# Decoder layer on one core: a recurrence and a second norm moved within the tail, and rotated sums taken from PSUM

### Which function is being tuned?

```python
# attention: 16 heads of 128, window 64, x + (attention(rmsnorm(x)) @ wo.T + low rank)
Q = _lora_proj(h, wq, qA, qB, lora_scale)   # K, V alike: h @ Wb.T + h @ A.T @ Bm.T * scale
Q = _apply_rope(Q, cos, sin)                # x * cos + rotated * sin; K alike
attn = jax.nn.softmax(scores + mask[None, None], axis=-1)
return residual + out

# recurrence, one step of the scan over positions
ww = u + kt
q = jnp.maximum(pp, ww)
e1 = jnp.exp(pp - q)
e2 = jnp.exp(ww - q)
y_t = (e1 * aa + e2 * vt) / (e1 * bb + e2)
ww2 = pp + w
q2 = jnp.maximum(ww2, kt)
e1b = jnp.exp(ww2 - q2)
e2b = jnp.exp(kt - q2)
new_carry = (e1b * aa + e2b * vt, e1b * bb + e2b, q2)

# feed-forward: spline_reconstruct interpolates each weight from its control points
inter = jax.nn.silu(gate) * up
return jnp.einsum('bsi,hi->bsh', inter, down_w)

x = _layernorm(x + _L0_attn_ref(x, ...), axis=-1)
x = _layernorm(x + _L0_xattn_ref(8, 128, 256, L0_xattn_time_decay, L0_xattn_time_first, x, ctx_2048), axis=-1)
x = _layernorm(x + _L0_ffn_ref(x, L0_ffn_gate_cp, L0_ffn_up_cp, L0_ffn_down_cp), axis=-1)
```

### What does the change do?

- The ring block of a query or key projection is multiplied by the cosine in place, and both rotated sums read that PSUM bank on VectorE; GpSimd's sum of the keys is gone. The bank is held until the sum, not until the cosine.
- The recurrence forms one difference (key minus running maximum) in place of two, and the four exponentials take their offsets as activation biases. For group 1 the scans read the keys straight from PSUM, without ScalarE's copy.
- The steps of group 0's recurrence are placed elsewhere within units 21 to 30; units 30 and 31 are written out.
- In the tail, group 1's transposes for the recurrence stand before `gate_up(3)`, `y_to_tokens(1)` before `down(5)`, and the programs of the other engines are reordered to match. Layer norms 1, 2 and 3 are applied half by VectorE and half by ScalarE, with a shift from GpSimd. In the second feed-forward three `down` steps stand last.
- Two sets of spline coefficients are used in turn, the second in the buffer of the low-rank factors. At the start, the low part of those factors moves from GpSimd to VectorE, and the scaling of x for group 1 from VectorE to ScalarE.

```diff
-        coef_hi = sb("coef_hi", [96, 2 * CHUNK], F32R)
-        coef_lo = sb("coef_lo", [96, 2 * CHUNK], F32R)
+        coef_hi = [sb("coef_hi", [96, 2 * CHUNK], F32R), la[:, 0:2 * CHUNK]]
+        coef_lo = [sb("coef_lo", [96, 2 * CHUNK], F32R), la[:, 2 * CHUNK:4 * CHUNK]]
 
...
-        k_ext, top, keep, add_k, add_v, aa, bb, e_old, e_new, new_v = [
-            [first_set[i], first_set[i], first_set[i], tail_set[i]] for i in range(10)]
+        keep, add_k, add_v, aa, bb, e_old, e_new, new_v = [
+            [first_set[i], first_set[i], first_set[i], tail_set[i]] for i in range(2, 10)]
+        k_now = batches(early[:, 0:GT])
+        top = [batches(early[:, SCAN:SCAN + GT])] * 3 + [batches(unit_bufs[:, SCAN:SCAN + GT])]
 
...
-                        pe.wait_ge(cos_done, 2 * old[1] + old[2] + 1)
+                        pe.wait_ge((q_ready, k_ready)[old[2]], old[1] + 1)
...
                 pe.wait_ge(coef_ready, p + 1)
                 bank = claim("spline", p, w)
-                pe.matmul(bank[:, :], phi[0:96, w, :], coef_hi[:, :], start=True, stop=False)
-                pe.matmul(bank[:, :], phi[0:96, w, :], coef_lo[:, :], start=False, stop=True).then_inc(blk_full, 1)
+                pe.matmul(bank[:, :], phi[0:96, w, :], coef_hi[p % 2][:, :], start=True, stop=False)
+                pe.matmul(bank[:, :], phi[0:96, w, :], coef_lo[p % 2][:, :], start=False, stop=True
...
@@ -614,53 +626,77 @@
             pe.wait_ge(mask_cast, 1)
             x_to_features(0)
             keep_busy(6, wo_bank[0])
-            for s in range(UNITS):
+            for s in range(30):
                 if s == PHASE:
                     pe.wait_ge(phi_cast, 1)
                 slot(s)
-
-
+            project(30, 0)
+            project(30, 1)
+            scores(29)
+            spline_weights(7, 0)
+            turn_probs(28)
+            values(15, 0)
+            probs_v(28)
+            out_project(27)
+            spline_weights(7, 1)
+            project(31, 0)
+            scores(30)
+            project(31, 1)
+            spline_weights(7, 2)
+            turn_probs(29)
+            probs_v(29)
+            out_project(28)
+            values(15, 1)
             y_to_tokens(0)
-            scores(UNITS - 1)
-            turn_probs(UNITS - 2)
-            out_project(UNITS - 3)
-            probs_v(UNITS - 2)
+            scores(31)
+            turn_probs(30)
+            out_project(29)
+            probs_v(30)
+            keep_busy(8, claim("gate", 0))
             x2_to_features(0)
-            keep_busy(8, claim("gate", 0))
-            turn_probs(UNITS - 1)
-            out_project(UNITS - 2)
-            probs_v(UNITS - 1)
+            turn_probs(31)
+            out_project(30)
+            probs_v(31)
             gate_up(0)
-            out_project(UNITS - 1)
+            out_project(31)
             gate_up(1)
             gate_up(2)
-            down(0)
-            gate_up(3)
             x1_to_channels(1, 0)
             x1_to_channels(1, 1)
+            gate_up(3)
+            down(0)
+            gate_up(4)
             down(1)
-            gate_up(4)
             down(2)
             gate_up(5)
+            keep_busy(14, wo_bank[0])
+            gate_up(6)
+            gate_up(7)
             down(3)
-            gate_up(6)
-            pe.wait_ge(k_copied, 4)
-            keep_busy(14, wo_bank[0])
             down(4)
-            gate_up(7)
+            y_to_tokens(1)
+            keep_busy(12, claim("gate", IB))
             down(5)
             down(6)
-            y_to_tokens(1)
+            keep_busy(3, claim("gate", IB))
+            x2_to_features(1)
             down(7)
-            keep_busy(12, claim("gate", IB))
-            x2_to_features(1)
-            keep_busy(3, claim("gate", IB))
-            for ib in range(IB):
-                gate_up(IB + ib)
-                if ib > 1:
-                    down(IB + ib - 2)
-            down(2 * IB - 2)
-            down(2 * IB - 1)
+            gate_up(8)
+            gate_up(9)
+            gate_up(10)
+            gate_up(11)
+            down(8)
+            gate_up(12)
+            down(9)
+            down(10)
+            gate_up(13)
+            down(11)
+            down(12)
+            gate_up(14)
+            gate_up(15)
+            down(13)
+            down(14)
+            down(15)
 
 
         @block.scalar
...
             def copy_k(n):
-                g, c = n // DC, n % DC
-                if g == 0:
-                    wait_block(act, "x1", c)
-                    bank = bank_of(("x1", c))
-                else:
-                    act.wait_ge(x1t_full, c + 1)
-                    bank = wo_bank[c]
-                act.wait_ge(exts_set, 8 if n == 3 else 4)
-                if n in (1, 2):
-
-                    act.wait_ge(out_gap_ready, n)
-                    act.wait_ge(state_gap_ready, n)
-                copy(k_ext[n][:, :, 1:], bank[:, :].rearrange("p (b t) -> p b t", b=GB), ACT.Copy
-                     ).then_inc(k_copied, 1)
+                wait_block(act, "x1", n)
+                act.wait_ge(exts_set, 6)
+                if n == 1:
+                    act.wait_ge(gap_ready, n)
+                copy(flat3(k_now), bank_of(("x1", n))[:, :], ACT.Copy).then_inc(k_copied, 1)
+
+            def gap(n):
+                return top[n][:, :, 0:T - 1]
 
             def exp_add_k(n):
 
-                act.wait_ge(state_gap_ready, n + 1)
+                c = n % DC
+                act.wait_ge(gap_ready, n + 1)
                 if n in (1, 2):
                     act.wait_ge(add_v_ready, n)
                     act.wait_ge(bb_ready, n)
-                copy(add_k[n][:, :, 1:], keep[n][:, :, 1:], ACT.Relu).then_inc(add_k_arg, 1)
+                copy(add_k[n][:, :, 2:], gap(n), ACT.Relu, scale=-1.0, bias=decay[:, c:c + 1]).then_inc(add_k_arg, 1)
                 act.wait_ge(add_k_arg, n + 1)
-                copy(add_k[n][:, :, 1:], add_k[n][:, :, 1:], ACT.Exp, scale=-1.0).then_inc(add_k_ready, 1)
+                copy(add_k[n][:, :, 2:], add_k[n][:, :, 2:], ACT.Exp, scale=-1.0).then_inc(add_k_ready, 1)
 
...
+            def norm_apply_act(n, g):
+
+                half_at = n % 2
+                act.wait_ge(ln_inv_ready, n + 1)
+                act.wait_ge(ln_shift_ready, n)
+                for j in (2, 3):
+                    b = GB * g + j
+                    copy(x_raw[:, b, :], x_raw[:, b, :], ACT.Identity, bias=ln_shift[:, half_at, j:j + 1],
+                         scale=ln_inv[:, half_at, j:j + 1]).then_inc(ln_ready_act, 1)
...
-                if s == 24:
-                    copy_k(1)
+                if s == 25:
+                    exp_new(0)
...
+                    copy(decay_less[:, :], sm[:, 1, :], ACT.Exp).then_inc(decay_exp, 1)
...
                     high_coef(p + 1)
-                if s == 21:
-                    copy_k(0)
-                if s == 22:
-                    exp_add_k(0)
...
-                if s == 24:
-                    exp_new(0)
-                if s == 25:
-                    exp_old(0)
...
+            norm_apply_act(1, 0)
             x2_high(0)
-            copy_probs(UNITS - 1)
-            high_out(UNITS - 1)
+            copy_probs(31)
+            high_out(31)
             gate_tanh(0)
             gate_tanh(1)
+            norm_apply_act(2, 1)
             inner_high(0)
+            inner_high(1)
             gate_tanh(2)
-            inner_high(1)
-            copy_k(2)
-            copy_k(3)
             gate_tanh(3)
+            exp_new(2)
+            exp_add_k(2)
+            exp_add_k(3)
+            exp_keep(2)
             inner_high(2)
-            exp_add_k(2)
-            exp_keep(2)
+            exp_old(2)
             gate_tanh(4)
+            exp_keep(3)
+            exp_old(3)
             inner_high(3)
-            exp_add_k(3)
-            exp_keep(3)
-            exp_new(2)
-            exp_old(2)
+            exp_new(3)
+            inner_high(4)
             gate_tanh(5)
-            inner_high(4)
-            exp_new(3)
-            exp_old(3)
             gate_tanh(6)
+            gate_tanh(7)
             inner_high(5)
-            gate_tanh(7)
             inner_high(6)
             inner_high(7)
+            norm_apply_act(3, 1)
             x2_high(1)
...
-                wait_for(dve, (q_ready, k_ready)[m], u)
-                v.tensor_tensor(straight[m][:, :, :], bank_of(("proj", u, m))[:, :].rearrange("p (b t) -> p b t", b=GB),
-                                rope_cos[m].unsqueeze(1).to_broadcast([P, GB, T]), ALU.mult).then_inc(cos_done, 1)
+                bank = bank_of(("proj", u, m))[:, :].rearrange("p (b t) -> p b t", b=GB)
+                v.tensor_tensor(bank, bank, rope_cos[m].unsqueeze(1).to_broadcast([P, GB, T]), ALU.mult
+                                ).then_inc(cos_done, 1)
 
             def add_rotated(u, m):
 
-                dst = (q_t, k_t)[m][u % 2]
                 dve.wait_ge(turned_ready, 2 * u + m + 1)
```

(273 more changed lines are left out.)

242 lines of the change are left out of this document (116 added, 126 removed).

### What did one profiled run look like?

One profiled execution on the slowest core, in us unless ns is written; L12 is line 12 of the kernel. 1 busy time (PEld: TensorE's weight loads), 2 busy tenths in 40 slices (PEclk: granted clock), 3 DMA queues, 4 the chain that ended last, 5 costly groups with the idle time before them and its releaser, 6 DMA issues.

```text
span 424.2 us, 7470 instructions
## 1 busy us (share of the span) xinstructions
PE 385.0 (91%) x2532; PEld 348.5 (82%) x2532; DVE 300.0 (71%) x491; ACT 254.7 (60%) x634; POOL 279.3 (66%) x234
## 2 busy tenths in 40 slices
PE   9685999999999999999999898899978989589993
PEld 8574999999999998999988797798867878487882
DVE  1769687777878965586756587787873789857334
ACT  4465677777677757776766865797652267112220
POOL 3277658687586767869877799889940349932331
PEclk9999799999999999999999999899999999999997
DMA  8946263645641000325262534251100000000101
GB/s 270 315 158 242 76 241 121 248 152 191 243 148 65 22 1 29 109 82 190 69 193 53 176 98 149 62 187 38 49 2 0 2 1 1 2 0 2 49 2 49
DMA packets 13861, 43.34 MB, mean 102 GB/s; under 512 B 1600, under 2 KB 5568, under 8 KB 12288
## 3 DMA queue, kind: packets, MB, share of 16 engines
q1 hardware_dynamic: 11264, 29.63, 20.3%
q0 software_dynamic: 1728, 12.58, 9.2%
q10 hardware_dynamic: 832, 0.66, 0.5%
HBM read 29.23 MB, written 13.63 MB: 101 GB/s over the span
## 4 chain that ended last, share of the span: by engine, by line
PE 58%; DVE 11%; POOL 9%; issue 8%; ACT 4%; POOLq 0%; DVEq 0%; ACTq 0%
PE ring L362 10%; PE ring L364 10%; PE ring L363 10%; PE to_bank L485 5%; PE s_bank L468 4%; PE wo_bank L362 3%; PE wo_bank L363 3%; PE wo_bank L364 3%; PE to_bank L477 2%; DVE straight L963 2%; PE ring L410 1%; POOL unit_bufs L1370 1%; POOL coef L1387 1%; PE s_bank L465 1%; DVE stats L1033 1%
## 5 line engine op out<-in xcount | busy, mean ns | idle before, releaser
L1351 POOL TENSOR_TENSOR turned<-turned,cst 128x512 f32<-128x512 f32 x64 | 83.9, 1321 | 27.9 <-ACT turned L681 27.2
L963 DVE TENSOR_TENSOR straight<-ring,cst 128x512 f32<-128x512 f32 x64 | 43.8, 684 | 37.2 <-ACT turned L681 37.2
L362 PE MATMUL ring<-xt_hi,wset 128*128 128x512 f32 x128 | 52.4, 409 | 2.9 <-DVE early L980 1.2
L1370 POOL TENSOR_TENSOR unit_bufs<-unit_bufs,row_inv 128x512 f32<-128x512 f32 x32 | 33.3, 1040 | 30.3 <-DVE row_inv L1015 30.3
L364 PE MATMUL ring<-xt_hi,wset 128*128 128x512 f32 x128 | 50.8, 397 | 0.0
L363 PE MATMUL ring<-xt_lo,wset 128*128 128x512 f32 x128 | 50.7, 396 | 0.0
L702 ACT ACTIVATE unit_bufs<-s_bank,neg_max 128x128 f32<-128x128 f32 x128 | 45.2, 371 | 8.8 <-DVE neg_max L1008 8.8
L973 DVE TENSOR_TENSOR unit_bufs<-straight,turned 128x512 f32<-128x512 f32 x48 | 48.2, 1007 | 2.6 <-POOL turned L1351 2.6
L680 ACT ACTIVATE turned<-ring 64x512 f32<-64x512 f32 x64 | 38.1, 596 | 14.2 <-PE ring L364 13.3
L1365 POOL TENSOR_TENSOR wset<-early,wset 128x512 fp32r<-128x512 f32 x31 | 43.8, 1424 | 3.1 <-ACT wset L694 3.1
L362 PE MATMUL ring<-wset,xt_hi 128*128 128x256 f32 x128 | 37.2, 291 | 7.7 <-DVE straight L963 4.3
(11 more groups left out here) (200 smaller groups left out, 1099.8 us busy)
## 6 DMA issues: line engine op xcount, KB each, us to landing
stash<-wset SPq DMA_DIRECT2D x6, 1536.0 KB, 5.8
wset<-stash POOLq DMA_DIRECT2D x6, 1536.0 KB, 7.9
early<-in_w_qkv_dram SPq DMA_DIRECT2D x8, 512.0 KB, 3.8
stash<-wset SPq DMA_DIRECT2D x6, 512.0 KB, 2.9
wset<-stash POOLq DMA_DIRECT2D x6, 512.0 KB, 4.3
early<-in_w_qkv_dram SPq DMA_DIRECT2D x8, 256.0 KB, 3.5
early<-in_w_o_dram SPq DMA_DIRECT2D x8, 256.0 KB, 2.7
early<-in_lora_b_dram SPq DMA_DIRECT2D x9, 192.0 KB, 2.6
```

The lines of the kernel that those rows point to most:

```text
L362: pe.matmul(dst, lh, rh, start=first, stop=False, skip_group_check=True)
L963: v.tensor_tensor(straight[m][:, :, :], bank_of(("proj", u, m))[:, :].rearrange("p (b t) -> p b t", b=GB), rope_cos[m].unsqueeze(1).to_bro ...
L1351: gp.tensor_tensor(turned[m][:, :, :], turned[m][:, :, :], rope_sin[m].unsqueeze(1).to_broadcast([P, GB, T]), ALU.mult).then_inc(turned_re ...
```

### How fast was the old version?

| | |
|---|---|
| time, median of 3 runs | 427.94 us (427.3 to 428.27) |
| profiled execution, its own time | 425.97 us |
| its span in the trace | 424.2 us |
| TensorE (PE) busy | 385.0 us, 91% |
| VectorE (DVE) busy | 300.0 us, 71% |
| GpSimd (POOL) busy | 279.3 us, 66% |
| ScalarE (ACT) busy | 254.7 us, 60% |
| mean granted TensorE clock | 0.979 of full speed |

### What was predicted before the run?

TensorE was taken as the limit in most of the kernel, but waiting for others where the change acts. Gains of 8 + 1.5 + 1 + 2 + 1, less 1.5, made 12 us: 416.0 us, range 409.5 to 423.5.

### What happened to the run time?

Change in run time: -5.6%.

The changed kernel took 402.5 us (402.0 to 403.97) beside 427.62 us (425.71 to 428.27) of the kernel before: the ratio is 0.9438, with a 95% interval of 0.9406 to 0.947, or 25.1 us between the medians. The profiled execution took 403.97 us with a span of 402.2 us.

What follows compares the result with a forecast made beforehand.

Steps and rivals of the forecast that it cites:

- The units, put at 1 us: Attention units: cheaper rotated sums and no GpSimd key sums give 1 us, TensorE being idle only 2.9 us in 30.
- The longer hold of the ring bank: Last 30 units: next projection stalls 0.5 us or more in each, ending near 433 us; slower had chance 0.06.
- The price of a sum from PSUM: Units: a rotated sum from PSUM costs about 0.68 us, like the cosine, not 1.01 us.
- 8 us on the recurrence chain and its earlier start: Tail: chain starts about 4.5 us earlier, drops the 0.61 us copy, reorders GpSimd's steps; 7 to 9 us, counted 8.
- 1.5 on the norms: Tail: halved norm application and a shorter way from last sum to second feed-forward give about 1.5 us.
- 2 on the stretch around group 0's second norm: 300 to 325 us, TensorE idle 5.2 us: written-out units give back about 2 us.
- Three down products kept for the end: Second feed-forward: three down products kept for the end hide about 1 us.
- 1.5 us subtracted for new waits and a lower clock: Whole sum: 1.5 us taken off the gain for new waits and a lower clock after them.

Runs made afterwards that it cites:

- two others with the same tail: Changed kernel with group 0's recurrence steps at their old places, 409.61 us; changed kernel with one spline coefficient set, made at its old place, 405.79 us.

### Why was the prediction wrong: one window read in place of the units' pace, and the start left out?

I forecast 12 us faster, 416.0 us with a range down to 409.5. It came to 402.5, 25 us faster. The direction was right; the sum was half the size. The main cause of the measured outcome is that TensorE stopped waiting for the other three engines' in-order programs: its idle time fell by 17.0 us, from 39.2 to 22.2. The 22.0 us between the traces were gained in three places, 3.9 us at the start, 8.2 + 2.8 us in units 22 to 28 and 28 to 31, and 7.9 us in the tail, less 0.7 us between units 3 and 22. The largest is the stretch of the attention units that also carry group 0's recurrence.

**The units, put at 1 us.** This is the step that failed most. The prediction read one window, 240 to 270 us, saw TensorE idle for 2.9 us in 30, and took 1 us of it for the sums. The whole loss there is read from the pace instead. TensorE's units take 9.0 and 8.6 us in turn where nothing waits; before the change units 23, 24, 26 and 27 took 9.9, 11.4, 10.7 and 12.1 (a unit counted from the scores of the one before it to its own). From unit 22's scores to unit 28's it was 61.9 us, and after the change 53.7. At the undisturbed pace six units take 52.8 us, so 9.1 us were lost there, where TensorE was idle for only 5.5. The first line is this stretch in the kernel before, the second the same stretch in the kernel before with the changed start alone, the third in the kernel after (width; busy time and count of TensorE, its weight loads, VectorE, ScalarE and GpSimd; granted clock; DMA share; GB/s):

```profile
223.10:285.00 61.90, 56.43 (x366) 50.64 (x365) 45.26 (x64) 46.99 (x118) 52.25 (x44) 0.97 0.37 118
```

```profile
216.60:278.50 61.90, 54.92 (x365) 49.08 (x364) 45.29 (x64) 46.79 (x118) 52.23 (x44) 1.00 0.36 118
```

```profile
219.90:273.60 53.70, 53.37 (x365) 48.94 (x364) 41.27 (x67) 46.19 (x118) 41.55 (x37) 1.00 0.45 144
```

From before to after TensorE was busy 3.1 us less for the same work, and idle 0.3 us instead of 5.5; the two make the 8.2. Part of the busy time before is a lowered clock, 0.97 against 1.00, but that is not what made the stretch long: the second line has the same 61.9 us at 1.00, with TensorE idle for 7.0 us instead. So the other engines set the length. Of the 5.5 us idle before the change, 2.8 ended with VectorE's low parts of the spline weights, 1.8 with GpSimd's low spline coefficients and 0.8 with a copy of ScalarE.

**What made the gain there.** Three parts of the change did it together, and they do not add. Rotated sums from PSUM put alone into the kernel before gave 2.1 us in this stretch. The changed kernel without them, with all else kept, was only 1.2 us shorter there than the kernel before. The sums and the rest together gave 8.2. Taken from the changed kernel, the sums cost 7.0 us here, the new places of the recurrence steps 7.0 us, and the coefficients' second set with their new place 3.0 us. My reading, argued from the traces and not shown by a run of its own: each of three in-order programs has to get round within TensorE's 9 us, and they hand work to each other, so the slowest part alone sets the pace, and taking away one excess only brings out the next. GpSimd's round in the kernel before shows the excess:

```profile
245.17 3.46 POOL L1351 TENSOR_TENSOR turned<-turned,cst 128x512 f32<-128x512 f32 x2
248.72 1.61 POOL L1359 TENSOR_TENSOR unit_bufs<-straight,turned 128x512 f32<-128x512 f32 x1
250.28 1.04 POOL L1370 TENSOR_TENSOR unit_bufs<-unit_bufs,row_inv 128x512 f32<-128x512 f32 x1
...
251.88 1.30 POOL L1387 TENSOR_TENSOR coef<-spline_tab,knot_rows 96x512 f32<-96x512 f32 x1
253.93 1.42 POOL L1392 TENSOR_TENSOR coef_lo<-coef,coef_hi 96x512 fp32r<-96x512 f32 x1 [0.74 <-ACT coef_hi L728]
255.31 1.19 POOL L1420 TENSOR_TENSOR early<-early 128x512 f32<-128x512 f32 x1
256.57 1.19 POOL L1425 TENSOR_TENSOR early<-early 128x512 f32<-128x512 f32 x1
```

From the first sine at 245.2 us to the end at 257.8, where the next unit's sines begin, are 12.6 us, and TensorE's unit takes 9.0. A key sum (1.61 us), a coefficient pair with its wait (3.5 us) and two recurrence products (2.4 us) fall into one unit. The change removes the first, moves the second to the other kind of unit and spreads the third.

**The start, left out.** Moving the scaling of group 1's x from VectorE to ScalarE, with the low-rank factors' low part to VectorE and a later first weight on GpSimd, was not priced at all. Put alone into the kernel before, these three gave 6.9 us (419.4 against 426.3), the larger gain of the two parts that were tried by themselves, the other being the PSUM sums. Four scalings of 256 columns had taken 4.06 us on VectorE ahead of a cosine, and TensorE had waited 4.04 us for that cosine; on ScalarE they take 1.70 us in the changed kernel. With the changed start alone that wait was 1.24 us. The clock added to it: behind the long wait the granted clock of 40 to 50 us was 0.66 in the kernel before, and 1.00 with the changed start. From unit 1's scores to unit 2's it took 14.7 us before and 9.6 with the changed start, 5.1 us less, of which the shorter wait is 2.8. I cannot say how the 6.9 us divide among the three parts.

**The longer hold of the ring bank, my strongest way to the other side.** It is real but small, and it sits where I did not look. The prediction feared 0.5 us or more in each of 30 units. With the sums from PSUM the scores of unit 3 come at 55.0 us, without them, all else kept, at 52.2: the sums with their hold cost 2.8 us in the first units, and nothing that shows between units 3 and 22 (164.9 and 165.0 us). Part of the 2.8 is again the clock, 0.83 over 20 to 30 us and 0.84 over 40 to 50 with the sums from PSUM, and 1.00 in both without them; in a trace with such sums where it was 1.00 over 20 to 30 us (one coefficient set put back) unit 3 came at 53.8. The cost is so between 1.6 and 2.8 us. In the kernel before, whose start had the longer wait, the hold did not show (59.0 against 58.9 us). That is why the start gives 3.9 us of its 6.5 in the changed kernel. TensorE's product there waits for the sum, not the cosine:

```profile
38.78 0.36 PE L373 MATMUL ring<-wset,xt_hi 128*128 128x256 f32 x1 [2.20 <-DVE unit_bufs L1055]
```

**The price of a sum from PSUM,** put at 0.68 us like the cosine, was right: 0.682. The Trainium skill, "GPSIMD Engine Reference", section "Specifications", says that GpSimd's SBUF interfaces are shared with VectorE and that contention arises with VectorE instructions that have two SBUF inputs. The traces agree. The sums with two SBUF inputs in the kernel before took 0.674 us where GpSimd had nothing running and up to 1.771 us beside its work, 1.007 in the mean; those with a PSUM input in the kernel after took 0.678 to 0.692 with or without GpSimd beside them (the lines give shortest, median and longest in ns):

```profile
L973 DVE TENSOR_TENSOR unit_bufs<-straight,turned x48: 674/927/1771, 23.0 to 308.4; 128x512 f32<-128x512 f32 x48
```

```profile
L1055 DVE TENSOR_TENSOR unit_bufs<-ring,turned x64: 678/681/692, 21.3 to 297.1; 128x512 f32<-128x512 f32 x64
```

**The tail.** The prediction put 8 us on the recurrence chain and its earlier start, 1.5 on the norms, and 2 on the stretch around group 0's second norm. From unit 29's scores to the second feed-forward the kernel took 89.1 us before and 78.4 after: 10.7 us, where the prediction had 11.5. Group 1's transposes came 4.5 us earlier after unit 31's scores (26.5 us before, 22.0 after), as forecast. With the old order of the first feed-forward put back the tail was 3.5 us longer and the kernel 4.6 us slower, so the order is a little under half of the tail's 7.9. The traces divide the rest. Measured from unit 31's scores, the transposes came at 25.0 us with the old order put back, so 1.5 us of the 4.5 were won ahead of them by the steps around unit 31 and the split norms, and 3.0 by the order. From the transposes to the second y it took 30.7 us before, 27.1 with the old order and 26.7 after, so the shorter recurrence is worth 3.5 us and the order next to nothing there. From the second y to the second feed-forward, where the forecast had 1.5 us for the halved norm and a shorter way, it took 12.6 us before and 13.2 after: that gain did not come in this trace. It took 11.7 us in two others with the same tail, where the granted clock stayed at 1.00.

A new wait stands at that place. VectorE in the kernel after (first y, inner product, second y), then TensorE's gate block and its transposes of y:

```profile
341.02 1.75 DVE L1234 TENSOR_TENSOR early<-early 128x512 f32<-128x512 f32 x1 [0.17 <-POOL early L1541]
342.69 0.68 DVE L1258 SCALAR_TENSOR_TENSOR turned<-straight,ring 128x512 f32<-128x512 f32 x1
...
347.44 0.69 DVE L1234 TENSOR_TENSOR early<-unit_bufs 128x512 f32<-128x512 f32 x1
```

```profile
343.51 0.62 PE L373 MATMUL ring<-xt_hi,fw_hi 128*128 128x512 f32 x1 [1.82 <-DVE turned L1258]
...
350.79 1.03 PE L571 MATMUL wo_bank<-cst,early 128*128 128x128 f32 x8
```

The second y is there at 348.1 us and its transposes begin at 350.8. TensorE is still at a gate block and two down blocks, because the gate block waited 1.82 us for the inner product at 342.69, which stood behind the first y. After that wait the block's first products followed each other at 0.43 us instead of 0.23, and the granted clock of 343 to 352 us was 0.81 in the mean: part of it at the lower level of 1.2 GHz, the rest at 2.4. In the two traces where it stayed at 1.00 the same wait stood there, and the transposes began 1.1 us behind the second y instead of 2.7.

**Three down products kept for the end, put at 1 us,** were a misreading of the diff. In the kernel before, the loop's last round already left `down(13)` behind the last gate block, and `down(14)` and `down(15)` followed it; the written-out order ends alike. The rest of the kernel took 41.5 and 41.6 us.

**1.5 us subtracted for new waits and a lower clock** had the wrong sign as a whole: TensorE's idle time fell by 17.0 us and its mean granted clock did not fall, 0.982 against 0.979. What there was of such a loss was the bank's hold at the start, up to 2.8 us, and the 1.5 us by which the tail was longer where the clock fell.

What stays open: how much of the 7.0 us for the places belongs to each engine's steps, why units 28 to 31 gained 2.8 us (they lost 3.9 with the sums taken out, 1.4 with one coefficient set, 0.9 with the old places), and what joining the two differences is worth. No run put the new places or the second coefficient set into the kernel before by themselves.

### What carries over to other kernels?

Where several in-order engines hand work round once per tile, price the change by the pace of the tiles against the undisturbed one, not by the idle time of one window, and write out each engine's round with all that falls into one tile. Parts that relieve such a round do not add: one alone may give 2 us and the last of them 7, so a part that gives nothing by itself is not yet shown to be useless. Look at the first tiles too, where an engine's one-off work stands ahead of what the busiest engine waits for.

### What did the runs show of the hardware?

VectorE's fp32 sum of 512 columns with both inputs in SBUF took 0.674 us while GpSimd had nothing running and up to 1.771 us beside it, 1.007 in the mean; with one input in PSUM it took 0.682 us beside GpSimd or not. Four scalings of 256 columns took 4.06 us on VectorE: three of them, while GpSimd worked, about 1.3 us each, and the last, once GpSimd had stopped, 0.34. On ScalarE the four took 1.70 us. GpSimd's product of two SBUF tiles took 1.18 us at its shortest and up to 2.13 us beside VectorE's recurrence scans, as in these two lines of the kernel after; the first ran while VectorE's scans with two SBUF inputs were under way, the second beside a reciprocal:

```profile
334.41 2.11 POOL L1525 TENSOR_TENSOR early<-early 128x512 f32<-128x512 f32 x1
...
338.63 1.19 POOL L1520 TENSOR_TENSOR unit_bufs<-unit_bufs 128x512 f32<-128x512 f32 x1
```
